# First projections in eight PSUM banks as the input comes; output scaling on ScalarE, the near tile's mask on GpSimd

## The diff under test

The first part, up to the first attention step, is written anew: 26 items instead of ten jobs, with K of the second key head among them, each item's sum in a bank of its own (ps, eight banks), and PE takes four of the 32 feature chunks of every item as that piece of X lands. The remaining list of jobs is four shorter, and heads 1 to 3 have a share of three jobs a head in place of four, head 0 four in place of five. In the attention steps ACT scales the output (act_output) as its last act of the step, DVE takes the inverse (dve_inverse) as its last, behind the mask and the rotary work, where it did both ahead of the mask; POOL builds the mask of the near tile and multiplies it in (pool_near), and PE's last transposes of a step wait for that as well. Weights of the third block on come by another ring of two buffers.

```diff
 GROUP_STEP = _step_of_group()
 
 
+def _items(q):
+
+    return [("K", 0)] + [("Q", 0)] * (q % 2) + [("K", 1)] + [("V", x) for x in range(4)]
+
+
+ITEMS = [(q, kind, x) for q in range(4) for kind, x in _items(q)]
+NFIRST = len(ITEMS)
+
+FIRST_ROPES = [item for item in ITEMS if item[1] != "V"]
+FIRST_BANK = {("K", 0): 0, ("K", 1): 1, ("Q", 0): 2, ("V", 0): 4, ("V", 1): 5, ("V", 2): 6, ("V", 3): 7}
...
-    for q in range(4):
-        jobs += [("K", 0, q, 0), ("V", 0, q, 1)]
-        if q % 2:
-            jobs.append(("Q", 0, q // 2, 2))
     for g in range(NKV):
-        if g:
-            jobs += [("K", g, q, 6 * g) for q in range(4)] + [("V", g, q, 6 * g + 1) for q in range(4)]
+        if g > 1:
+            jobs += [("K", g, q, 6 * g) for q in range(4)]
+        if g > 0:
+            jobs += [("V", g, q, 6 * g + 1) for q in range(4)]
...
+PER_HEAD = [4, 3, 3, 3] + [4] * (NH - 4)
...
     with contextlib.ExitStack() as s:
         sb = lambda n, sh, dt: s.enter_context(nc.sbuf_tensor(n, sh, dt))
 
...
+
+
+def _own(t, x, ch):
+
+    return t.X[:, 2 * x:2 * x + 2, ch, :].rearrange("p a (b c) -> p a b c", c=256)[:, :, :, 128:256]
+
+
+def pe_start(te, t, s):
+
+    for q in range(4):
+        for k in range(8):
+            te.wait_ge(s[f"xk_in{8 * q + k}"], 16)
+            for kind, x in _items(q):
+                bank = t.ps[FIRST_BANK[kind, x]]
+                w = {("K", 0): t.wb[0], ("K", 1): t.wk1, ("Q", 0): t.wq0}.get((kind, x), t.wb[1])
+                sem = {("K", 0): "w_in0", ("K", 1): "w_in3", ("Q", 0): "w_in2"}.get((kind, x), "w_in1")
+                if k % 4 == 0 and x < 2 and q < 2:
+                    te.wait_ge(s[sem + "ab"[k // 4]], 16)
+                if k == 0 and kind == "V" and q > 0:
+                    te.wait_ge(s["v0_ev"], 4 * (q - 1) + x + 1)
+                if k == 0 and kind == "K" and q > 0:
+                    te.wait_ge(s["rope_ok"], FIRST_ROPES.index((q - 1, kind, x)) + 1)
+                if k == 0 and kind == "Q" and q > 1:
+                    te.wait_ge(s["rope_ok"], FIRST_ROPES.index((q - 2, kind, x)) + 1)
+                for ch in range(4 * k, 4 * k + 4):
+                    if kind == "V":
+                        ins = te.matmul(bank[:, 0:128], t.X[:, q, ch, x * 128:(x + 1) * 128],
+                                        w[:, ch * 128:(ch + 1) * 128], start=(ch == 0), stop=(ch == 31))
+                    elif kind == "K":
+                        ins = te.matmul(bank[:], w[:, ch * 128:(ch + 1) * 128], t.X[:, q, ch, :],
+                                        start=(ch == 0), stop=(ch == 31))
+                    else:
+
+                        ins = te.matmul(bank[:], w[:, ch * 128:(ch + 1) * 128], _own(t, q // 2, ch),
+                                        start=(ch == 0), stop=(ch == 31))
+                if k == 7:
+                    ins.then_inc(s["st_mm"], 1)
+        for r, item in enumerate(FIRST_ROPES):
+            if item[0] == q:
+                pe_rotate(te, t, s, r, t.ps[FIRST_BANK[item[1:]]])
 
 
 def pe_projection(te, t, s):
 
     for j, (kind, g, x, blk) in enumerate(JOBS):
         bank = t.pp[j % 2]
-        w = t.wq0 if blk == 2 else t.wb[blk % 2 if blk < 2 else (blk + 1) % 2]
...
     if T_AT[n, g] > 0:
         te.wait_ge(s["pt_ev"], T_AT[n, g])
...
+        v.wait_ge(s["o_ev"], n)
     v.reciprocal(t.rz[:], t.po[:, 128:129]).then_inc(s["rz_ok"], 1)
-    v.wait_ge(s["rz_ok"], n + 1)
...
-        v.wait_ge(s["t_mm"], OT_AT[n // 8 - 1] + 1)
-    v.tensor_scalar(t.Osb[:, i * 128:(i + 1) * 128], t.po[:, 0:128], t.rz[:, 0:1], None,
-                    ALU.mult).then_inc(s["o_ev"], 1)
 
 
 def dve_mask(v, t, s, n):
     i = _unit(n)
     e = t.E[n % 2]
     v.wait_ge(s["m01_ok"], MASKED[n + 1])
-    v.tensor_tensor(t.wm[:].rearrange("p (c k) -> p c k", k=16), t.trib[:].rearrange("p (c k) -> p c k", k=16),
-                    t.M01[:, 16 * i:16 * i + 8].to_broadcast([128, 8, 16]), ALU.max).then_inc(s["wm_ok"], 1)
     for kt0, nt in _mids(i):
         v.wait_ge(s["exp_ok"], HALF[n] + 1 if kt0 + nt <= 8 else HALF[n + 1])
         part = e[:, kt0 * 128:(kt0 + nt) * 128].rearrange("p (c k) -> p c k", k=16)
         v.tensor_tensor(part, part, t.M01[:, kt0 * 8:(kt0 + nt) * 8].to_broadcast([128, nt * 8, 16]),
                         ALU.mult).then_inc(s["p_ok"], 1)
-    v.wait_ge(s["exp_ok"], HALF[n + 1])
-    v.wait_ge(s["wm_ok"], MASKED[n + 1])
-    near = e[:, 256 * i:256 * i + 128]
-    v.tensor_tensor(near, near, t.wm[:], ALU.mult).then_inc(s["p_ok"], 1)
 
 
 def dve_program(v, t, s):
     v.memset(t.V[0][:, :, 128:129], 1.0).then_inc(s["ones"], 1)
-    v.memset(t.V[1][:, :, 128:129], 1.0).then_inc(s["ones"], 1)
     v.wait_ge(s["const"], 16 * CONST_DMAS)
-    for j in _jobs_at(ROT_AT, -1, 0, "KQ"):
-        dve_rope(v, t, s, j, True)
+    for r, (q, kind, x) in enumerate(FIRST_ROPES):
+        dve_rope(v, t, s, r, kind, x if kind == "K" else 0, q if kind == "K" else q // 2,
+                 t.ps[FIRST_BANK[kind, x]], True)
     for n in range(NSTEP + 3):
         if n < NSTEP:
             dve_choose(v, t, s, n)
-        if 2 <= n < NSTEP + 2:
-            dve_output(v, t, s, n - 2)
         for j in _jobs_at(ROT_AT, n, 0, "KQ"):
-            dve_rope(v, t, s, j, False)
+            dve_rope(v, t, s, ROPES[j], *JOBS[j][0:3], t.pp[j % 2], False)
         if n < NSTEP and _unit(n):
             dve_mask(v, t, s, n)
+        if n == 8:
+
+            v.wait_ge(s["p_mm"], 2)
+            v.memset(t.V[1][:, :, 128:129], 1.0).then_inc(s["ones"], 1)
         for j in _jobs_at(ROT_AT, n, 1, "KQ") + _jobs_at(ROT_AT, n, 2, "KQ"):
-            dve_rope(v, t, s, j, False)
+            dve_rope(v, t, s, ROPES[j], *JOBS[j][0:3], t.pp[j % 2], False)
+        if 2 <= n < NSTEP + 2:
+            dve_inverse(v, t, s, n - 2)
     v.wait_ge(s["o_ev"], NSTEP)
     _arrive(v, s, 1)
 
...
+        sc.wait_ge(s["t_mm"], OT_AT[hh - 1] + 1)
+    sc.activation(t.Osb[:, i * 128:(i + 1) * 128], t.po[:, 0:128], AF.Copy,
+                  scale=t.rz[:, 0:1]).then_inc(s["o_ev"], 1)
+
+
 def act_program(sc, t, s):
-    for j in range(NFIRST):
-        act_projected(sc, t, s, j)
+    for k, (q, kind, x) in enumerate(ITEMS):
+        sc.wait_ge(s["st_mm"], k + 1)
+        if kind == "V":
+            sc.copy(t.V[0][:, 4 * q + x, 0:128], t.ps[FIRST_BANK[kind, x]][:, 0:128]).then_inc(s["v0_ev"], 1)
+        else:
+            act_half(sc, t, s, FIRST_ROPES.index((q, kind, x)), t.ps[FIRST_BANK[kind, x]])
     for n in range(NSTEP + 3):
         if n % 8 == 2 and n >= 10:
             hh = n // 8 - 1
             act_projected(sc, t, s, j)
         for u in [u for u in range(NUNIT) if PART_END[u] == (n, 2)]:
             act_partial(sc, t, s, u)
+        if 2 <= n < NSTEP + 2:
+            act_output(sc, t, s, n - 2)
     sc.wait_ge(s["pt_ev"], OT_AT[NH - 1] + 1)
     _arrive(sc, s, 1)
...
+def pool_half(gp, t, s, blk, dst, sem, a):
+    gp.dma_start(out=dst, in_=t.wall[blk, :, a * 2048:(a + 1) * 2048]).then_inc(s[f"w_in{sem}" + "ab"[a]], 16)
+
...
+def pool_x(gp, t, s, tq, ks):
+    for k in ks:
+        gp.dma_start(out=t.X[:, tq, 4 * k:4 * k + 4, :],
+                     in_=t.xk[tq, :, 2048 * k:2048 * (k + 1)]).then_inc(s[f"xk_in{8 * tq + k}"], 16)
+
+
+def pool_near(gp, t, s, n):
+
+    i = _unit(n)
+    gp.wait_ge(s["m01_ok"], MASKED[n + 1])
+    if MASKED[n]:
+        gp.wait_ge(s["n_ok"], MASKED[n])
+    gp.tensor_tensor(t.wm[:].rearrange("p (c k) -> p c k", k=16), t.trib[:].rearrange("p (c k) -> p c k", k=16),
+                     t.M01[:, 16 * i:16 * i + 8].to_broadcast([128, 8, 16]), ALU.add).then_inc(s["wm_ok"], 1)
...
 
 
 def pool_program(gp, t, s):
-    pool_block(gp, t, s, 0)
-    pool_x(gp, t, s, 0, 0)
-    pool_block(gp, t, s, 1)
-    pool_x(gp, t, s, 0, 1)
-    pool_x(gp, t, s, 1, 0)
-    pool_block(gp, t, s, 2)
-    pool_x(gp, t, s, 1, 1)
-    for tq in (2, 3):
-        for a in range(2):
-            pool_x(gp, t, s, tq, a)
+    for a in range(2):
+        pool_half(gp, t, s, 0, t.wb[0][:, a * 2048:(a + 1) * 2048], 0, a)
+        pool_x(gp, t, s, 0, [4 * a])
+        pool_half(gp, t, s, 6, t.wk1[:, a * 2048:(a + 1) * 2048], 3, a)
+        pool_half(gp, t, s, 1, t.wb[1][:, a * 2048:(a + 1) * 2048], 1, a)
+        pool_x(gp, t, s, 0, range(4 * a + 1, 4 * a + 4))
+    for a in range(2):
+        pool_half(gp, t, s, 2, t.wq0[:, a * 2048:(a + 1) * 2048], 2, a)
+        pool_x(gp, t, s, 1, range(4 * a, 4 * a + 4))
+    pool_x(gp, t, s, 2, range(8))
+    pool_x(gp, t, s, 3, range(8))
+    for a in range(2):
+        pool_half(gp, t, s, 3, (t.wq1a, t.wq1b)[a][:], 4, a)
     gp.wait_ge(s["const"], 16 * CONST_DMAS)
     for n in range(NSTEP + 3):
-        for blk in range(3, NBLOCK):
-            at = JOB_END[BLOCK_END[blk - 3 if blk < 5 else blk - 2]][0]
-            if at + 1 == n:
-                pool_block(gp, t, s, blk)
+        for place in range(len(RING)):
+            if n == (JOB_END[BLOCK_END[RING[place - 2]]][0] + 1 if place >= 2 else 0):
```

(135 more changed lines are left out.)

17 lines of the change are left out of this document (5 added, 12 removed).

## The program it belongs to

```python
q = (x @ wq.T).reshape(b, s, 32, 128).transpose(0, 2, 1, 3)
k = (x @ wk.T).reshape(b, s, 8, 128).transpose(0, 2, 1, 3)
v = (x @ wv.T).reshape(b, s, 8, 128).transpose(0, 2, 1, 3)
q = q * cos + _rotate_half(q) * sin
k = k * cos + _rotate_half(k) * sin
k, v = jnp.repeat(k, 4, axis=1), jnp.repeat(v, 4, axis=1)
scores = jnp.einsum('bhqd,bhkd->bhqk', q, k) / math.sqrt(128)
masked = jnp.where(causal, scores, NEG)
chunk_max = masked.reshape(b, 32, s, 128, 16).max(axis=-1)
_, topk_idx = jax.lax.top_k(chunk_max, 8)
tok_mask = ...            # the 16 keys of each of the 8 chosen chunks
allowed = causal & (tok_mask | (k_pos < 128) | (k_pos > q_pos - 128))
attn = jax.nn.softmax(jnp.where(allowed, scores, NEG), axis=-1)
out = jnp.einsum('bhqk,bhkd->bhqd', attn, v)
x1 = layernorm(x + out.reshape(b, s, 4096) @ wo.T)
...                       # FFN: 64 rank-16 experts, the 16 best of each token
y = layernorm(x1 + ffn(x1, A, B, Wr))
```

## The kernel as it stood

| | us |
|---|---|
| median of 3 runs | 2376.32 (2368.87 to 2499.25) |
| the profiled execution | 2371.42 |
| its span, slowest core (others from 2354.0) | 2369.9 |
| PE busy | 2107.7 (89%) |
| DVE busy | 1328.0 (56%) |
| ACT busy | 886.4 (37%) |
| POOL busy | 200.0 (8%) |
| casting DMA queue, share of 16 engines | 31.6% |

### Profiler output for the unedited kernel

How to read it: one execution, slowest core, us unless ns; L and a number is a source line. 1 busy time by engine, 2 the same in 40 slices (tenths; PEclk the granted TensorE clock), 3 DMA queues, 4 the chain that set the end, 5 groups by cost and what they waited for, 6 DMA issues and landing times.

```text
span 2369.9 us, 46007 instructions; the slowest of 8 cores (2354.0 to 2369.9 us)
## 1 busy us (share of the span) xinstructions
PE 2107.7 (89%) x16928; PEld 1241.9 (52%) x16928; DVE 1328.0 (56%) x2969; ACT 886.4 (37%) x1068; POOL 200.0 (8%) x271
## 2 busy tenths in 40 slices
PE   2779899999999999999999999796999999786997
PEld 1445665665675575575575575453444444343543
DVE  0127777778768767767867867864000002454186
ACT  0014445454444444454454454542000000656222
POOL 3002001101101101101101101000000000000000
PEclk9899999999999999999999999798999999998998
DMA  9945324424434234133223333524644443682273
GB/s 172 168 72 77 41 42 63 59 37 63 63 44 66 45 52 76 25 62 67 51 46 59 59 47 58 117 80 101 115 78 72 74 85 86 240 311 110 68 287 160
DMA packets 61929, 213.39 MB, mean 90 GB/s; under 512 B 33680, under 2 KB 33680, under 8 KB 51216
## 3 DMA queue, kind: packets, MB, share of 16 engines
q0 software_dynamic: 23952, 117.98, 31.6%
q1 hardware_dynamic: 37760, 92.48, 11.3%
HBM read 291.70 MB, written 53.48 MB: 146 GB/s over the span
## 4 chain that ended last, share of the span: by engine, by line
PE 72%; ACT 8%; DMA 7%; issue 5%; DVE 5%; another core or an unknown queue 1%; POOL 0%; DVEq 0%; ACTq 0%; SPq 0%; POOLq 0%; PEldq 0%
PE pp L369 16%; PE pb L506 14%; PE pp L359 9%; PE pp L365 8%; PE pt L435 5%; ACT PT L824 5%; PE pb L568 4%; PE pS L414 4%; PE po L449 4%; DMA wo<-wop 3%; DMA X<-xk 2%; PE ph L546 2%; PE pp L391 2%; ACT E L814 1%
## 5 line engine op out<-in xcount | busy, mean ns | idle before, releaser
L824 ACT COPY PT<-pt 128x1024 bf16<-128x1024 bf16 (+3 forms) x384 | 306.2, 797 | 607.2 <-PE pt L435 512.2
L369 PE MATMUL pp<-X,wb 128*128 128x512 bf16 x1984 | 489.6, 380 | 1.4 <-DVE Q L629 1.4
L637 DVE TENSOR_REDUCE Cm<-pS 128x64 f32<-128x1024 f32 (+3 forms) x384 | 353.9, 949 | 43.6 <-PE pS L417 24.0
L506 PE MATMUL pb<-wo,OTr 128*128 128x512 bf16 x1568 | 342.8, 381 | 16.2 <-DMA wo<-wop 14.6
L814 ACT ACTIVATE E<-pS,ngm 128x1024 bf16<-128x1024 f32 (+3 forms) x384 | 332.9, 904 | 59.7 <-DVE ngm L645 59.6
L365 PE MATMUL pp<-X,wb 128*128 128x512 bf16 x1024 | 258.4, 387 | 73.1 <-DMA X<-xk 38.7
L671 DVE TENSOR_TENSOR E<-E,M 128x1024 bf16<-128x1024 bf16 (+1 forms) x320 | 281.7, 905 | 64.3 <-ACT E L814 61.5
L369 PEld LDWEIGHTS pp<-X,wb 128*128 128x128 bf16 x1984 | 183.4, 98 | 173.2 <-issue 4.7
L506 PEld LDWEIGHTS pb<-wo,OTr 128*128 128x128 bf16 x1568 | 154.0, 98 | 204.6 <-issue 24.9
L359 PE MATMUL pp<-wb,X 128*128 128x128 bf16 x4096 | 256.6, 220 | 2.9 <-issue 2.9
L435 PE MATMUL pt<-identb,E 128*128 128x128 bf16 x2304 | 194.4, 221 | 67.3 <-ACT PT L824 60.0
(11 more groups left out here) (94 smaller groups left out, 1957.6 us busy)
## 6 DMA issues: line engine op xcount, KB each, us to landing
wb<-wall POOLq DMA_DIRECT2D x94, 512.0 KB, 8.4
wo<-wop POOLq DMA_DIRECT2D x32, 1024.0 KB, 8.4
X<-xk POOLq DMA_DIRECT2D x32, 512.0 KB, 71.5
xz<-xo SPq DMA_DIRECT2D x8, 2048.0 KB, 9.8
x1scr<-xz SPq DMA_DIRECT2D x6, 2048.0 KB, 11.3
Y<-x1scr SPq DMA_DIRECT2D x6, 2048.0 KB, 13.5
y<-Y SPq DMA_DIRECT2D x6, 2048.0 KB, 7.5
abscr<-ap POOLq DMA_DIRECT2D x8, 1024.0 KB, 18.6
```

The costliest lines, as they stand in the source:

```text
L369: ins = te.matmul(bank[:], w[:, ch * 128:(ch + 1) * 128], own, start=(ch == 0), stop=(ch == 31))
L506: ins = te.matmul(t.pb[u][:], t.OTr[:, u, hh, :], t.wo[hh // 8][:, (hh % 8) * 512:(hh % 8 + 1) * 512], start=(hh == (NSPILL if dt == 0 els ...
L637: v.tensor_reduce(t.Cm[:, a * 64:a * 64 + width // 16], t.pS[(HALF[n] + a) % 2][:, 0:width].rearrange("p (c k) -> p c k", k=16), AX.X, ALU ...
L824: sc.copy(t.PT[k % 3][:, 0:nt * 128], t.pt[:, 0:nt * 128]).then_inc(s["pt_ev"], 1)
```

## Measured

Run time went up by 3.3%.

The changed kernel takes 2449.7 us in the median (2448.66 to 2509.64, five runs) against 2376.32 before: 3.3% slower, ratio 1.0326 with a 95% interval of 1.0308 to 1.0344. All ratios here leave out executions in which the cores of one die ran at a lower clock and took longer.

A forecast was written before the change was run, and what follows sets the result against it. The prediction took TensorE to bound the attention steps, busy 376.4 of 400 us. From 2371 us it took 22 us for matrix work moved out and 20 us for shorter waits: 2329 us, 8 times in 10 within 2296 to 2364.

The forecast's parts named there:

- Matrix work out of the steps: Four K jobs of the second key head (27.7 us) leave the attention steps, first scores some 5 us later: -22 us net.
- 20 us given back in the steps: Attention steps: VectorE freed of scaling, near product and a 130 us wait; TensorE's 52 us wait for copies shrinks by 20.
- ScalarE has room for the scaling: Attention steps: ScalarE, busy 195 of 400 us, can take over the output scaling; no cost was given.
- GpSimd's near mask: Attention steps: the near product (320 ns) leaves VectorE; GpSimd's mask ending late counted only within the slower case.
- The way to the other side that was named: Attention steps: late inverse holds ScalarE, GpSimd's mask late; 351 ns in 256 steps, 90 us, 2439 us; slower by over 2%: 0.06.

## Review

### Why the prediction was wrong

The forecast was 2329 us, faster; the kernel takes 2449.7 and is slower. The main cause is the place of the inverse of the row sum in VectorE's order. The change put this operation of 160 ns behind the step's rotary work; ScalarE's scaling waits for it (312 us in the attention steps), ScalarE's next copies stand behind that scaling, and TensorE, which bounds the steps, waited 113 us for its output bank po to come free. With the inverse moved ahead of the rotary work and nothing else touched, the kernel took 2396.3 and 2399.8 us: some 50 us of the 77 us lost.

The attention steps, from the first to the last scores, in kernels that each differ in one thing from the one above. Each is a mean over cores of one profiled execution, without those cores whose granted clock was 0.81 from 160 to 320 us:

| | steps, us | more than the line above |
|---|---|---|
| the kernel before | 1458.8 | |
| only the first part and the job list of the change | 1438.6 | -20 |
| besides, GpSimd builds the near mask | 1458.8 | +20 |
| GpSimd multiplies it in too | 1468.7 | +10 |
| ScalarE scales, inverse still ahead of the mask | 1477.8 | +9 |
| inverse between mask and rotary work | 1481.2 | +3 |
| inverse behind the rotary work: the change | 1535.3 | +54 |

Cores of one kernel lie within 10 us of each other, so the 3 us may be nothing. The whole times of all executions, taken on dies whose four cores kept their clock, give the same differences within 5 us. The sum is 77 us, and with the first scores, which come 4 us later in the mean, 81 us; the spans of these two executions differ by 79 us in the mean over the cores. The order of the lines matters: scaling on ScalarE and the late inverse together make the steps 67 us longer with the near mask on GpSimd, and 49 us without it. The rotary work that stands ahead of the inverse waits for GpSimd only where GpSimd multiplies the near mask in.

The forecast, step by step:

- Matrix work out of the steps: four jobs of 6.92 us, less 5 us of later first scores, 22 us gained. The mechanism was right. With the first part changed alone the steps are 20 us shorter and the first scores come 2 us later. The ratio over whole executions shows only 0.9974, 6 us, because in five of eight of them two cores of a die were granted a lower clock and one of these set the time; in the profiled one this was so from 160 to 320 us. Why those cores and not others stays open.
- 20 us given back in the steps, because VectorE no longer stands 130 us for the output product and loses 671 ns a step, so that TensorE would wait less for ScalarE's copies. This is the step that failed. VectorE's wait went, and it had cost nothing while it was there: with the scaling on ScalarE and the inverse ahead of the mask VectorE waited 137 us for the output product, with the inverse behind the mask 3 us, and the steps took 1477.8 and 1481.2 us. TensorE's wait for the copies did fall in the changed kernel, from 52.2 to 13.9 us, but not as a gain. With the inverse ahead of the mask it was 47.0 us from 240 to 1400 us, and 47.6 in the kernel before; it fell where TensorE already stood for po instead. And the operation that VectorE waited for was not one to be put off: it frees po. Moving the wait off VectorE made it TensorE's, three times the size of what the copies' wait lost.
- "ScalarE has room for the scaling". Nearly true: on ScalarE, with the inverse ahead of the mask, the scaling makes the steps 9 us longer.
- GpSimd's near mask, which the forecast priced only as part of a risk and otherwise counted as work off VectorE. It costs 30 us by itself. 20 us come with building the mask there; VectorE's 1024-wide masks take 1405 ns beside it and 1224 without. 10 us come with the product, for which GpSimd waits until the exponentials are done; its rotary product comes behind that, and VectorE stood 40 us for it. TensorE meets all this as a longer wait for the exponentials ahead of the scores: 12.2 us without the near mask on GpSimd, 26.0 with the mask built there, 30.5 with the product too (240 to 1400 us).
- The way to the other side that was named (the inverse behind mask and rotations, ScalarE in order behind it, GpSimd late; 2439 us) is what happened, and the forecast put slower by over 2% at 0.06. Its chain is right; that its size is near is partly luck. It was worked out as 351 ns in each of 256 steps, and what was measured is 76 waits of TensorE, 1.4 us each in the mean, in 1160 us of the steps; the near mask's 30 us arise without that chain too, with the scaling on VectorE. It also named VectorE's mask as part of the delay, and that costs little of it, 3 us.

GpSimd's near product is also slow in itself where VectorE is at work. Two of them in the changed kernel (timeline, 600 to 640 us):

```profile
608.45 1.82 DVE L693 TENSOR_REDUCE Cm<-pS 128x64 f32<-128x1024 f32 x2 [0.41 <-PE pS L475]
...
608.57 0.42 POOL L1049 TENSOR_TENSOR E<-E,wm 128x128 bf16<-128x128 bf16 x1 [0.21 <-POOL wm L1045]
...
624.86 1.23 DVE L723 TENSOR_TENSOR E<-E,M 128x1024 bf16<-128x1024 bf16 x1 [1.97 <-ACT E L871]
...
625.27 1.10 POOL L1049 TENSOR_TENSOR E<-E,wm 128x128 bf16<-128x128 bf16 x1 [1.09 <-ACT E L871]
```

The same product takes 0.42 us beside a VectorE reduction that reads PSUM and 1.10 us beside a VectorE mask of two SBUF operands; it ends 0.28 us after that mask. The Trainium skill, SBUF — State Buffer (SBUF: two separate sides), says that GpSimd and a VectorE operation with two SBUF inputs share a pair of SBUF ports under an exclusive lock, so that one of them stands until the other's instruction is over. These rows agree: the longer product ends just behind the mask that it met. The Trainium skill, GPSIMD Engine Reference (Engine selection), puts two-operand elementwise work on GpSimd at about twice VectorE's time; here the product's mean is 720 ns against 320 ns on VectorE, 2.25 times, with whatever it waits beside VectorE's masks included; the 0.42 us of the first row are 1.3 times.

### What to carry to other kernels

An operation that frees a buffer of the bounding engine belongs early in its own engine's order, however short it is and however much that engine idles for it: ask of every operation that moves down an in-order queue who stands behind it. A helper engine that is given work which waits for late data gives up everything queued behind that work too, so the idle share of an engine is no measure of what it can take on. A wait on an engine that is not the bound is worth nothing until the trace shows that the bound waits for it. And before small parts are read from whole times, look at the clock of each core: here two cores with a lower one made the scaling on ScalarE look free, and GpSimd's product dearer than the building of its mask.

### What the runs showed of the hardware

On GpSimd the one-operand minimum of a 128x128 bf16 tile took 548 ns, longer than the two-operand sum of the same size (397 ns).

VectorE's two-operand mask of bf16 tiles slowed beside GpSimd's work: 128x1024 from 1224 to 1405 ns with GpSimd building the near mask, 128x512 from 689 to 814 ns with the product there too.

In the kernel with the first part alone, two cores of one die were granted 0.81 of TensorE's clock from 160 to 320 us, in both halves of that stretch, while the other six stood at 0.99 (2.4 GHz nearly throughout). TensorE had been busy 68 of the 80 us before on core 2, and as much on the others. 0.81 lies between the two levels of 1.2 and 2.4 GHz. These two cores ended 20 us behind the other two of their die. The same two cores had the same 0.81 in that stretch in two more profiled executions on this chip, with the scaling back on VectorE and with the inverse ahead of the mask; in the three profiled executions of kernels with this first part that show none (the changed kernel, the inverse between mask and rotary work, the near product back on VectorE) all eight cores were granted 0.97 to 0.99 there.
